# Three f32r products in place of each f32 matmul of a transformer's last stage, and the work around them moved

## The diff under test

In the last stage every weight and every activation that enters the three layers is kept as a top and a low part in f32r, and each f32 matmul becomes three f32r products. ScalarE makes the top parts by copying; VectorE subtracts to make the low parts of weights, x4 and h2, GpSimd those of h1. The middle layer has no pass of its own any more: its products for block j of the hidden layer are issued two blocks behind the first layer's (LAG = 2) and gather in four PSUM banks; h1 is held for three blocks. The next chunk's adapter products are issued between these blocks, and the transposes of the next x4 between the middle and the last layer. Loops over chunks are unrolled.

The weights of the conditional network's first and last layer are now chosen in the feed-forward stage, one piece of 128 rows per chunk, and stored to DRAM; the last stage loads the chosen ones. In the attention stage the nine loads for the next head, which were issued together after q tile 1, are issued in five groups after q tiles 1, 3, 5, 7 and 9, and the mask is added four tiles ahead instead of five. The identity matrix is made once for all stages. The core of the diff:

```diff
-MASK_AHEAD = 5
+MASK_AHEAD = 4
...
+HEAD_AT = (1, 3, 5, 7, 9)
...
+        def load_head(queue, b, h, side, r):
+
+            row, rows = b * H + h, slice(HD * r, HD * (r + 1))
+            if r < len(Q_PARTS):
                 queue.dma_start(qst[side][rows, :].bitcast(F32), q_rows[row, Q_PARTS[r]]).then_inc(head_loaded[side], 16)
                 queue.dma_start(kst[side][rows, :].bitcast(F32), k_rows[row, K_PARTS[r]]).then_inc(head_loaded[side], 16)
+            else:
+                queue.dma_start(vh[side].rearrange("p (c s) v -> p c (s v)", s=NS), v_rows[b, h]
+                                ).then_inc(head_loaded[side], 16)
...
-                    if q == 1 and not last:
-
-                        if not first:
-                            wait_apart(sp, pv_done, hd * PER_HEAD, sp_gate)
-                        load_head(sp, *((b + 1, 0) if batch_ends else (b, h + 1)), 1 - side)
+                    if q == 1 and not (first or last):
+                        wait_apart(sp, pv_done, hd * PER_HEAD, sp_gate)
+                    if q in HEAD_AT and not last:
+                        load_head(sp, *((b + 1, 0) if batch_ends else (b, h + 1)), 1 - side, HEAD_AT.index(q))
...
+                which, k = divmod(n, KD)
+                if n + 1 < N:
+                    wait_apart(sp, wo_done, (n + 2) * NS, sp_gate)
+                for i in range(3):
+                    weight = io[chosen_from[which][i]]
+                    sp.dma_start(ctxT[:, i, :], weight[k * P:(k + 1) * P, 0:D]).then_inc(raw_in, 16)
+                wait_apart(sp, chosen_made, (n + 1) * 6, sp_gate)
+                for b in range(B):
+                    sp.dma_start(chosen_dram[which, b, k * P:(k + 1) * P, :], ctxT[:, 3 - b, :]).then_inc(chosen_stored, 16)
+                if n + 1 == N:
...
+            def choose(n):
+
+                dve.wait_ge(raw_in, (n + 1) * 48)
+                for b in range(B):
+                    out = ctxT[:, 3 - b, :]
+                    for i, w in enumerate((2, 0, 1)):
+                        if i or b:
+                            dve.wait_ge(chosen_made, n * 6 + b * 3 + i)
+                        if i == 0:
+                            dve.tensor_scalar(out, ctxT[:, w, :], case[:, w, b:b + 1], None, ALU.mult
+                                              ).then_inc(chosen_made, 1)
+                        else:
+                            dve.scalar_tensor_tensor(out=out, in0=ctxT[:, w, :], scalar=case[:, w, b:b + 1], in1=out,
+                                                     op0=ALU.mult, op1=ALU.add).then_inc(chosen_made, 1)
+
...
+    LAG = 2
+    HELD = LAG + 1
...
+        x4 = [sb(f"d_x4{i}", [P, NS, D]) for i in range(2)]
+        x4T = sb("d_x4T", [P, 2, KD, CH], F32R)
+        g = sb("d_g", [P, 2, CH])
+        kept = sb("d_kept", [P, KD, CH])
+        h1 = sb("d_h1", [P, HELD, 2, CH], F32R)
+        h2 = sb("d_h2", [P, 2, KD, CH], F32R)
...
+            def lower(i):
+                pool.wait_ge(h1_copied, (i + 1) * 2)
+                pool.tensor_tensor(h1[:, i % HELD, 1, :], g[:, i % 2, :], h1[:, i % HELD, 0, :], ALU.subtract
+                                   ).then_inc(h1_low_ready, 1)
...
+            for n in range(N):
+                ahead = n + 1 < N
+                if ahead:
                     residual_bias(n + 1)
-                    rotation(n + 1, b_next)
-
-            batch_turns(pool, B, NC, chunk)
+                for j in range(K1):
+                    lower(n * K1 + j)
+                    if ahead and j == KD - 1:
+                        rotation(n + 1)
+                    if j == K1 - 2:
+                        last_bias(n)
...
+            def rotated(n):
+                b, x = batch(n), x4[n % 2]
+                norm1.rows(dve, n, x3, x3)
+                if n >= 2:
+                    dve.wait_ge(y_stored, (n - 1) * 16)
+                for s in range(NS):
+                    i = n * NS + s
+                    dve.wait_ge(norm1.done, n * Norm.SIZE + Norm.N_VAR + 2 + s)
+                    dve.tensor_tensor(x[:, s, :], x3[:, s, :], rot[b][:, 0, :], ALU.mult).then_inc(x4_steps, 1)
+                    dve.wait_ge(x4_steps, i * 3 + 1)
+                    dve.tensor_tensor(x[:, s, :], x[:, s, :], rot[b][:, 2, :], ALU.add).then_inc(x4_steps, 1)
+                    dve.wait_ge(x4_steps, i * 3 + 2)
+                    dve.wait_ge(swap_done, (i + 1) * 2)
+                    dve.tensor_tensor(x[:, s, :], x[:, s, :], swapped[:, :], ALU.add).then_inc(x4_steps, 1)
+
+            def lower_x4T(n):
+                for k in range(KD):
+                    dve.wait_ge(x4T_top_ready, n * KD + k + 1)
+                    dve.tensor_tensor(x4T[:, 1, k, :], t_bank[k % 2][:, :], x4T[:, 0, k, :], ALU.subtract
+                                      ).then_inc(x4T_low_ready, 1)
+
+            def keep(n, j):
+                dve.wait_ge(h1_copied, (n * K1 + j) * 2 + 1)
+                dve.tensor_scalar(kept[:, j, :], g[:, j % 2, :], not_sr[:, batch(n):batch(n) + 1], None, ALU.mult
+                                  ).then_inc(kept_ready, 1)
+
+            def make_h2(n, j):
+                b = batch(n)
+                dve.wait_ge(g2_made, n * KD + j + 1)
+                dve.wait_ge(kept_ready, n * KD + j + 1)
+                dve.scalar_tensor_tensor(out=g[:, j % 2, :], in0=g[:, j % 2, :], scalar=case[:, 2, b:b + 1],
+                                         in1=kept[:, j, :], op0=ALU.mult, op1=ALU.add).then_inc(h2_made, 1)
+
+            def lower_h2(n, j):
+                dve.wait_ge(h2_top_ready, n * KD + j + 1)
+                dve.tensor_tensor(h2[:, 1, j, :], g[:, j % 2, :], h2[:, 0, j, :], ALU.subtract
+                                  ).then_inc(h2_low_ready, 1)
...
+            for n in range(N):
+                ahead = n + 1 < N
+                for j in range(K1):
+                    if n == 0 and j < 3:
+                        lower_weight((SR, MID, LAST)[j])
+                    if j < KD:
+                        keep(n, j)
+                    if ahead and j in (1, 2):
+                        for s in range((j - 1) * 2, j * 2):
+                            first_residual(n + 1, s)
+                    if n == 0 and j == 2:
+                        expert(1)
+                    if ahead and j == 3:
+                        rotated(n + 1)
+                    if n == 0 and j == 4:
+                        turned_gain(1)
+                        assert st.n == N_PREP, st.n
+                if (n + 1) % NC == 0 and ahead:
+                    lower_weight(CHOSEN, 1)
+                if n and n % NC == 0:
+                    lower_weight(LAST, 1)
+                for j in range(0, KD, 2):
+                    for i in (j, j + 1):
+                        make_h2(n, i)
+                    for i in (j, j + 1):
+                        lower_h2(n, i)
+                if ahead:
+                    lower_x4T(n + 1)
                 for s in range(NS):
...
+                    sum_y(n, s)
                 result(n)
...
+                w, at = (w_chosen, j * P) if j < KD else (w_sr, (j - KD) * P)
+                passes = [(wp, 0, k) for k in range(KD) for wp in (0, 1)] + [(0, 1, k) for k in range(KD)]
+                for m, (wp, xp, k) in enumerate(passes):
+                    if j == 0 and xp == 1:
+                        pe.wait_ge(x4T_low_ready, n * KD + k + 1)
+                    last = pe.matmul(w_bank[j % 2][:, :], w[wp][:, k, at:at + P], x4T[:, xp, k, :],
+                                     start=(m == 0), stop=(m == len(passes) - 1))
+                last.then_inc(first_done, 1)
...
+            def middle_layer(n, j, o):
+                i = n * K1 + j
+                if n == 0 and j == 0:
+                    pe.wait_ge(w_low_ready, parts_count[MID, 0])
+                if j == 0 and n:
+                    pe.wait_ge(g2_made, (n - 1) * KD + o + 1)
+                pe.wait_ge(h1_low_ready, i + 1)
+                for m, (hp, wp) in enumerate(((0, 0), (0, 1), (1, 0))):
+                    last = pe.matmul(y_bank[o][:, :], w_mid[wp][:, j, o * P:(o + 1) * P], h1[:, i % HELD, hp, :],
+                                     start=(j == 0 and m == 0), stop=(j == K1 - 1 and m == 2))
+                last.then_inc(mid_done, 1)
...
+                passes = [(0, wp, k) for k in range(KD) for wp in (0, 1)] + [(1, 0, k) for k in range(KD)]
+                for m, (hp, wp, k) in enumerate(passes):
+                    last = pe.matmul(w_bank[s % 2][:, :], h2[:, hp, k, rows], w_last[wp][:, k, :],
+                                     start=(m == 0), stop=(m == len(passes) - 1))
+                last.then_inc(last_done, 1)
...
+            for n in range(N):
+                ahead = n + 1 < N
                 if ahead:
                     adapter_down(n + 1)
+                for j in range(K1):
+                    first_layer(n, j)
+                    if ahead and j == 0:
+                        if (n + 1) % NC == 0:
```

(240 more changed lines are left out.)

460 lines of the change are left out of this document (159 added, 301 removed).

## What the kernel has to compute

```python
# adapter
hidden = gelu(x @ down_W.T + down_b)                     # 512 -> 128
hidden = hidden @ Wsel.T + bsel + domain_emb[idx]        # expert chosen for each batch
x = layernorm(hidden @ up_W.T + up_b + x) * ln_gamma + ln_beta
# rotation: pairs of channels turned by theta and phi
...
# conditional network: condition is 0, 1 or 2 for each batch
out_nr  = gelu(x @ w1_nr  + b1_nr)  @ w2_nr  + b2_nr     # 512 -> 512 -> 512
out_tsr = gelu(x @ w1_tsr + b1_tsr) @ w2_tsr + b2_tsr
h = gelu(x @ w1_sr + b1_sr)                              # 512 -> 1024
h = gelu(h @ w2_sr + b2_sr)                              # 1024 -> 512
out_sr = h @ w3_sr + b3_sr
out = where(c == 0, out_nr, where(c == 1, out_tsr, where(c == 2, out_sr, 0)))
y = layernorm(x + out) * gamma + beta
```

## Baseline

| | |
|---|---|
| median of 3 runs | 4482.38 us (4479.74 to 4491.14) |
| the profiled execution | 4478.91 us, span 4476.9 us |
| TensorE (PE) busy | 4220.1 us, 94% of the span |
| VectorE (DVE), ScalarE (ACT), GpSimd (POOL) busy | 2733.6, 2771.4, 2780.5 us |
| PE busy from 4000 to 4100 us (last stage) | 93.56 of 100 us, granted clock 1.00 |
| PE busy from 3740 to 3760 us (start of the last stage) | 4.37 of 20 us, granted clock 0.59 |

### Its profile

The page is one execution under the profiler, slowest core; times in us unless marked ns, Lnnn a source line. Parts: engine busy times, 40 slices in busy tenths (PEclk is TensorE's granted clock), DMA queues, the critical chain, the costliest instruction groups (busy, mean ns, idle before and its releaser), DMA issues. The chain is left out here.

```text
span 4476.9 us, 98340 instructions
## 1 busy us (share of the span) xinstructions
PE 4220.1 (94%) x35281; PEld 3329.7 (74%) x35281; DVE 2733.6 (61%) x7505; ACT 2771.4 (62%) x3955; POOL 2780.5 (62%) x2520
## 2 busy tenths in 40 slices
PE   7886999999999999999999999699999996999998
PEld 6665888888888888888888888577777783444443
DVE  5563888888888877887888888322222227545353
ACT  4444999999899988999999999432222231212221
POOL 5563888888888888898889898432222221322120
PEclk9997999999999999999999999799999997999999
DMA  6769777777777797878787876411111104000000
GB/s 210 248 217 310 267 256 269 254 273 253 274 252 274 253 315 249 270 257 270 254 272 256 272 252 235 129 29 29 29 29 29 29 10 146 28 19 24 23 19 19
DMA packets 267038, 795.05 MB, mean 178 GB/s; under 512 B 85888, under 2 KB 135568, under 8 KB 191248
## 3 DMA queue, kind: packets, MB, share of 16 engines
q1 hardware_dynamic: 265488, 776.55, 52.2%
q10 hardware_dynamic: 1152, 12.98, 0.7%
HBM read 698.87 MB, written 90.58 MB: 176 GB/s over the span
## 5 line engine op out<-in xcount | busy, mean ns | idle before, releaser
L688 DVE CUSTOM_DVE_ANT_0 b_scores<-b_s_bank,b_scores 128x512 f32<-128x512 f32 x2048 | 1411.8, 689 | 500.0 <-PE b_s_bank L855 415.8
L677 POOL TENSOR_TENSOR b_low<-b_probs 128x512 f16<-128x512 f32 x1536 | 1568.5, 1042 | 131.0 <-ACT b_probs L769 101.0
L769 ACT ACTIVATE b_probs<-b_t_bank 128x512 f32<-128x512 f32 x2048 | 1212.9, 593 | 240.8 <-PE b_t_bank L849 199.8
L762 ACT ACTIVATE b_scores<-b_scores,b_shift 128x1024 f32<-128x1024 f32 x1024 | 1169.0, 1142 | 20.5 <-DVE b_lifted L693 20.5
L849 PE MATMUL b_t_bank<-b_ident,b_scores 128*128 128x128 f32 x6144 | 1003.6, 272 | 0.0
L847 PE MATMUL b_s_bank<-b_kst,b_qst 128*128 128x512 f32 x2046 | 992.5, 485 | 11.1 <-DMA b_mask_add<-mask_add 6.1
L835 PE MATMUL b_o_bank<-b_vh,b_probs 128*128 128x99 bf16 x8192 | 892.1, 208 | 28.8 <-POOL b_low L677 28.7
L849 PEld LDWEIGHTS b_t_bank<-b_ident,b_scores 128*128 128x128 f32 x6144 | 795.9, 140 | 143.9 <-issue 0.7
L836 PE MATMUL b_o_bank<-b_vh,b_low 128*128 128x66 bf16 x8192 | 863.7, 194 | 0.0
L835 PEld LDWEIGHTS b_o_bank<-b_vh,b_probs 128*128 128x128 bf16 x8192 | 711.2, 98 | 36.6 <-POOL b_low L677 36.4
L668 POOL TENSOR_TENSOR b_scores<-b_scores,b_mask_add 128x512 f32<-128x512 f32 x512 | 597.4, 1167 | 172.0 <-DMA b_scores<-in_fside 151.6
(11 more groups left out here) (210 smaller groups left out, 5228.1 us busy)
## 6 DMA issues: line engine op xcount, KB each, us to landing
b_scores<-in_fside SPq DMA_DIRECT2D x512, 1024.0 KB, 5.4
b_qst<-q SPq DMA_DIRECT2D x128, 256.0 KB, 8.3
b_kst<-k SPq DMA_DIRECT2D x128, 256.0 KB, 8.8
q<-a_parts SPq DMA_DIRECT2D x32, 512.0 KB, 5.1
k<-a_parts SPq DMA_DIRECT2D x32, 512.0 KB, 9.8
v<-a_v_out ACTq DMA_DIRECT2D x8, 1584.0 KB, 5.2
b_vh<-v SPq DMA_DIRECT2D x32, 396.0 KB, 12.7
a_x_in<-in_x SPq DMA_DIRECT2D x8, 1024.0 KB, 5.9
```

Source lines behind the costliest of these rows:

```text
L677: pool.tensor_tensor(low[t % 2][:, c, :], probs[t % 2][:, c, :], top[t % 2][:, c, :], ALU.subtract).then_inc(pool_low, 1)
L688: dve.tensor_tensor_reduce(scores[w][:, cols], s_bank[c % SB][:, :], scores[w][:, cols], -1.0, 3.0e38, ALU.add, ALU.min, chunk_min[w % 2][ ...
L762: act.activation(scores[w][:, cols], scores[w][:, cols], ACT.Exp, bias=shift[w][:, 0:1], scale=-1.0).then_inc(exp_done, 1)
L769: act.activation(probs[w % 2][:, c, :], t_bank[c][:, :], ACT.Copy).then_inc(copied, 1)
```

## Measured

Run time went down by 2.9%.

The kernel after takes 4352.8 us (median of 4 runs, 4351.55 to 4355.78), the kernel before in the same runs 4481.06 us (4478.13 to 4491.14). The ratio is 0.9711, 95% interval 0.9694 to 0.9728: 128 us less. The two profiled executions differ by 122.9 us (spans of 4476.9 and 4354.0 us), which fall on the stages like this; each row ends where the next begins, at the start of a TensorE product that both traces have.

The account below looks back on a forecast made before the run. The prediction took the adapter stage's chain of waits to be almost TensorE alone. From 4482 us it took 112 us for eight chunks and 6 us for spread head loads, giving 4364 us, range 4330 to 4410.

Parts of the forecast that it names:

- the last stage: Adapter stage with its eight chunks: net about 14 us less a chunk, 112 us for eight.
- the attention stage: Attention stage: spreading the head loads can win at most TensorE's 28.7 us of waiting for b_low; 6 us counted.
- fewer TensorE passes in the last stage: Three layers of a chunk: 80 f32 matmuls, 69.23 us, become 240 f32r products, 54 us, taking 15.2 us off.
- The price of a product: Layers of the last stage: an f32r product of 512 columns costs 0.225 us, as in the stage ahead; three cost 0.67 us.
- The new waits: TensorE in each chunk: about 4 us standing for h1 behind GpSimd's rotation, 2 us more where turned x4 is split.
- Carrying the next adapter between the layers: Each chunk of the last stage: hides perhaps 5 us of the 19.2 us of adapter products, transposes and short waits.
- Eight equal chunks: Last stage: the net gain of about 14 us a chunk taken for all eight chunks, 112 us.
- Ahead of chunk 0: Before the last stage's first chunk: choosing of weights leaves, but splitting weights and batch 1's expert crowd chunk 0; nothing counted.
- Choosing: Choosing of weights on VectorE ahead of chunk 0: its leaving frees some 10 us.
- The rival: Last stage: in-order GpSimd and VectorE queues hold TensorE some 18 us a chunk, 144 us against 127, near 4500 us; slower 0.02.

## Afterwards

### Why the prediction was right, and where two terms of it were wrong

The forecast was 4364 us with a range of 4330 to 4410; 4352.8 us were measured. The direction and the main mechanism held. But that the sum came out near was in part luck, because two terms erred to opposite sides: the last stage was counted at -112 us and gave -88 us (-93.5 in the chunks, +5.3 ahead of them), and the attention stage was counted at -6 us, while the stretch up to its end became 35.6 us shorter.

**The main cause: fewer TensorE passes in the last stage.** An f32 matmul of 512 columns took 69.23 / 80 = 0.865 us, three f32r products take 3 x 0.23 = 0.69 us, and a steady chunk fell from 88.42 to 74.92 us. With a fourth product added to the three, in the new order, a chunk took 88.40 us and the kernel 4461.09 us, and the eight chunks together took 712.6 us against 699.4 us before the change. So it is the number of products, not the order, that pays: from four products to three a steady chunk loses 13.5 us, while the new order at four products wins nothing in sum. It does take 3.50 us of standing out of a chunk (6.44 to 2.94 us), but four f32r products, at 0.917 us, are dearer than the f32 matmul, and TensorE's busy time there is 3.40 us longer. Three products in the old order were not run, so what the order is worth beside them is not measured. The Trainium skill, "FP8 and Floating Point Precision", section "TensorE Precision Notes", says that true FP32 goes through the array in four passes, high and low parts each by each. The traces agree as to size: 0.865 / 0.229 is 3.8.

**The price of a product: right.** Forecast 0.225 us from the feed-forward stage, measured 0.23 us; the layers lose 14.0 us a chunk instead of 15.2.

**The new waits: right in place, and nearly in size.** About 4 us were expected behind the rotation in GpSimd's queue and 2 us at the split of the turned x4. In the steady chunk read, TensorE waits 2.53 us for the first and 2.90 us for the second. Not foreseen was that the granted clock can fall after them: in that chunk to 0.54 for 3.4 us, with 1.54 us lost on 36 products. Carrying the next adapter between the layers was to hide 5 us of the chunk's other 19.2 us. Without the layers (55.2 us), the two waits and the loss of the clock, 12.7 us of the 74.92 us are left, so some 6.5 us were hidden; this is an estimate from these numbers.

**What a wait is worth: not asked.** With GpSimd's rotation rows issued between the blocks of h1 and the last bias moved behind them, the wait behind the rotation shrank by 21.5 us over the stage, but the kernel gained 5.3 us (4347.51 us), because the wait for the turned x4 grew by 16.2 us. The last bias then ran beside VectorE's work on h2 and stretched it (1.01 and 1.34 us instead of 0.75, 2.38 us for two instead of 1.48), and itself took 5.97 us instead of 5.07. The Trainium skill, "SBUF — State Buffer", section "SBUF: two separate sides", says that a GpSimd operation that reads SBUF and a VectorE operation with two SBUF inputs lock each other out of a shared port pair. These VectorE operations have two SBUF inputs, and the longer times on both engines agree with it; no run here tells the port from another cause.

**Eight equal chunks: the step that failed in the last stage.** A net 14 us was right for the steady chunks (13.5 us in the one read) and was multiplied by eight. Chunk 0 gained 4.5 us. Its chain shows why: VectorE splits the weights of the middle and the last layer (3.16 and 2.27 us on the chain) and picks batch 1's expert in it, and TensorE waits there 9.9 us in one piece for the low part behind the late rotation. Its granted clock was 0.88, and TensorE was busy 72.72 us, 3.5 us longer than in the steady chunk. The last chunk gained 9.5 us: no next chunk's transposes stand there between the middle and the last layer, TensorE waits 3.17 us for h2, and the last layer's 48 products take 14.12 us, where they take 11.21 us in the chunk ahead; the granted clock was 0.57 over the first 6.8 us. Chunk 5, the second of batch 1, gained 11.3 us at a granted clock of 0.93. None of these three was tried by itself. Ahead of chunk 0 nothing was counted, the choosing gone and the crowding set against each other; it became 5.3 us longer. Choosing, put at some 10 us, had held the chain there from 3762.26 to 3777.51 us, 15.3 us. In its place the kernel after has 18.8 us: split of the chosen weights, turning of x4, ScalarE's top part of the middle weights, turning of chunk 1's x2 and its down product, all ahead of the first layer. Its chain of waits:

```profile
3729.37 2.20 DVE d_w_chosen_low L1618
3732.22 1.98 PE d_t_bank L1853 x8
3734.82 3.51 ACT d_w_mid_top L1742
3738.87 1.98 PE d_t_bank L1843 x8
3741.53 6.59 PE d_t_bank L1860 x8
3748.12 2.77 PE d_w_bank L1891 x12
```

The down product (6.59 us) ran at a granted clock of 0.56; in the steady chunks it takes 3.44 us. That this order is what costs the 5.3 us is read from the chain alone; it was not tried.

**The attention stage: the step that failed most.** The prediction said that spreading the head loads can win at most the 28.7 us that TensorE waits for b_low (the low part of the attention probabilities, made for the most part by GpSimd), and counted 6. The stage itself became 34.4 us shorter (it also started 1.2 us earlier). With the loads spread alone the kernel took 4446.38 us, with the mask added four tiles ahead alone 4443.6 us, against 4478.43 us. In the kernel before, the bias tile behind nine head loads came late for GpSimd, once a head, 128.1 us in 30 waits between 500 and 2700 us; GpSimd then made b_low late for TensorE. Both edits end that, one by bringing the tile earlier, the other by asking for it 4.6 us later, more than the 4.35 us of the wait that was read. Two things were wrong in the step. The count of 6 us was a guess, with GpSimd's waits unread. And the bound was no bound: of the time that came back only 22.3 us had been idle time of TensorE, 13.3 us stood in the trace as busy. Some 1.2 us of those are the earlier start, and the granted clock explains little: in windows of 10 us from 430 us on it was below 1.00 three times before (0.86, 0.99, 0.84) and once after (0.91). The loads of the stationary operand of the same products, recorded apart, waited 36.4 us for b_low before and 7.2 us after, 29.2 us less, where the products' own wait fell by 22.2 us. So part of a wait may lie under the recorded end of the product ahead of it; this is argued, and what the 13.3 us were stays open.

**Slower.** The rival, with VectorE and GpSimd holding TensorE 18 us in each chunk, did not come: TensorE stands 5.71 us in a steady chunk, less than the 6.44 us of before. Chunk 0 comes nearest to it, with 13.0 us (85.72 us, of which 72.72 busy).

### What to carry to other kernels

Where a matmul in f32 bounds a stage, three f32r products cut a fifth of its time (0.865 to 0.69 us here), and that is worth a good deal of splitting on the other engines as long as TensorE waits less for them than it gains (5.4 us against 14.0 us in a steady chunk here); a reordering beside it should be priced by itself, as the fourth product did here. For a short, regular wait of an engine for a load, try asking later as well as loading earlier: a lookahead that leaves a load too little time to land turns an ordinary burst on the queue into a stall of the engine that works ahead. A recorded idle time of the engine that bounds a stage is no upper bound of what removing its wait gives back (22.3 us of 35.6 us here). A gain per step must not be multiplied over the first and the last step without reading those two.

### What the runs showed of the hardware that was not expected

TensorE's granted clock fell within chunks that keep it 92% busy (69.19 of 74.90 us): after 3.3 us with hardly any work and eight transposes it was 0.54 over the next 3.4 us, near the lower of its two levels (1.2 GHz), and products were 0.43 us apart instead of 0.23. In another chunk it was 0.63 for 4.6 us behind a wait of 2.53 us, with products at full clock up to that wait. The same waits of 2.53 and 2.89 us left it at 1.00 in other chunks of the same execution, so the length of the wait alone does not decide it. The kernel before also stands 6.44 us in a chunk, but its waits there were at most 1.6 us long (4000 to 4200 us), and it kept 1.00.

Four f32r products of 512 columns cost more than one f32 matmul: sixteen take 3.66 us, 0.229 us each and 0.917 us for four, against 0.865 us.
